# Graph convolution of layer 0 in one pass over the adjacency matrix

**Profiler page.** How to read it: one execution, slowest core, us unless ns; L and a number is a source line. 1 busy time by engine, 2 the same in 40 slices (tenths; PEclk the granted TensorE clock), 3 DMA queues, 4 the chain that set the end, 5 groups by cost and what they waited for, 6 DMA issues and landing times. The chain is left out here.

```text
span 1452.9 us, 18384 instructions; the slowest of 8 cores (1444.5 to 1452.9 us)
## 1 busy us (share of the span) xinstructions
PE 1256.4 (86%) x6545; PEld 892.5 (61%) x6545; DVE 984.7 (68%) x1963; ACT 611.9 (42%) x929; POOL 361.2 (25%) x358
## 2 busy tenths in 40 slices
PE   4689888999699975976999999989689999999963
PEld 2234334888556653964999999966555554655533
DVE  2456565755578844555999999666578867788733
ACT  3233435432143212333977777626223344433432
POOL 0000002500000080652322322010113556335541
PEclk9999999999699965997999999999579999999985
DMA  9999999520400000003999999410000000000000
GB/s 287 316 341 336 341 337 321 171 77 22 144 1 1 1 1 0 1 19 50 195 202 180 173 165 182 84 55 1 10 1 1 1 1 1 2 1 1 1 1 12
DMA packets 45644, 146.55 MB, mean 101 GB/s; under 512 B 8169, under 2 KB 18696, under 8 KB 38897
## 3 DMA queue, kind: packets, MB, share of 16 engines
q1 hardware_dynamic: 32449, 101.06, 21.6%
q0 software_dynamic: 13104, 44.31, 16.8%
HBM read 144.93 MB, written 0.43 MB: 100 GB/s over the span
## 5 line engine op out<-in xcount | busy, mean ns | idle before, releaser
L353 PE MATMUL gc_acc<-gc_cols,gc_xs 128*128 128x512 f32 x416 | 194.1, 622 | 52.1 <-DVE gc_xs L421 41.2
L2193 POOL TENSOR_TENSOR X<-X 128x624 f32<-128x624 f32 (+12 forms) x124 | 161.1, 1299 | 170.4 <-ACT X L2342 169.5
L1396 PE MATMUL ga_acc<-h_hi,ga_e_lo 128*128 128x258 f32 (+1 forms) x676 | 194.6, 288 | 7.2 <-DVE ga_e_lo L1327 5.6
L1398 PE MATMUL ga_acc<-h_hi,ga_e_hi 128*128 128x258 f32 (+1 forms) x676 | 192.7, 285 | 0.0
L1397 PE MATMUL ga_acc<-h_lo,ga_e_hi 128*128 128x258 f32 (+1 forms) x676 | 192.4, 285 | 0.0
L353 PEld LDWEIGHTS gc_acc<-gc_cols,gc_xs 128*128 128x128 f32 x416 | 80.9, 199 | 164.5 <-issue 144.9
L2342 ACT ACTIVATE X<-at_psR 128x832 f32<-128x832 f32 (+6 forms) x132 | 97.5, 738 | 144.3 <-PE at_psR L2284 71.5
L296 ACT ACTIVATE gc_junk<-gc_rows 128x3328 bf16<-128x3328 f32 x26 | 77.4, 2977 | 137.2 <-DMA gc_rows<-in_adj 137.2
L1396 PEld LDWEIGHTS ga_acc<-h_hi,ga_e_lo 128*128 128x128 f32 (+1 forms) x676 | 129.1, 191 | 9.6 <-DVE ga_e_lo L1327 6.5
L1397 PEld LDWEIGHTS ga_acc<-h_lo,ga_e_hi 128*128 128x128 f32 (+1 forms) x676 | 129.3, 191 | 0.0
L1398 PEld LDWEIGHTS ga_acc<-h_hi,ga_e_hi 128*128 128x128 f32 (+1 forms) x676 | 129.0, 191 | 0.0
(11 more groups left out here) (353 smaller groups left out, 2367.6 us busy)
## 6 DMA issues: line engine op xcount, KB each, us to landing
gc_rows<-in_adj SPq DMA_DIRECT2D x26, 1664.0 KB, 16.5
ga_ring<-in_adj_blocks POOLq DMA_DIRECT2D x78, 512.0 KB, 7.9
gc_cols<-in_adjT SPq DMA_DIRECT2D x26, 1024.0 KB, 19.3
gc_ring<-in_adjT SPq DMA_DIRECT2D x26, 512.0 KB, 12.8
gc_ring<-in_adjT SPq DMA_DIRECT2D x13, 256.0 KB, 2.8
ga_ring<-in_adj_tail POOLq DMA_DIRECT2D x13, 256.0 KB, 6.9
hy_win<-in_in_wT SPq DMA_DIRECT2D x1, 2336.0 KB
X<-in_x SPq DMA_DIRECT2D x1, 1408.0 KB
```

The source lines that it names most:

```text
L353: ins = pe.matmul(acc[:, b, c, :], xs[:, t, c * P:(c + 1) * P], cols[:, t % COLS, b * BLK:(b + 1) * BLK], start=(t == 0), stop=(t == NT - 1))
L1396: pe.matmul(to, lo, h_hi[0:r, 2 * k + j, :], start=(k + j == 0), stop=False)
L1398: ins = pe.matmul(to, hi, h_hi[0:r, 2 * k + j, :], start=False, stop=last)
L2193: eng.tensor_tensor(to, to, got, ALU.add).then_inc(done, 1)
```

**Timings so far.**

- time, median of 3 runs: 1455.28 us (1451.27 to 1500.04)
- the profiled execution: 1454.58 us, span 1452.9 us
- last matmul of the sweep: about 246.2 us
- last token's moments, end of the stage's work: 368.1 us
- first instruction of the next stage: 369.7 us
- DMA over the span: 146.55 MB

**Reference program.**

```python
x = x + _L0_gnn_ref(_layernorm(x, axis=-1), adj, L0_gnn_W, L0_gnn_b)

D = jnp.sum(adj, axis=1)
d_inv_sqrt = jnp.power(D + 1e-09, -0.5)
adj_norm = adj * d_inv_sqrt[:, None] * d_inv_sqrt[None, :]
h = adj_norm @ x
out = h @ W.T + b
return jax.nn.relu(out)
```

**Change tried.** The columns are parted differently: two blocks of 512 with fp32 matmuls, a third (early block 2) with split halves, all three accumulated over the whole sweep in six banks. The other 1792 columns (three blocks and the tail) are taken in 28 units: a unit is one of the four late column blocks over a chunk of four row tiles (the last chunk has two). From step 4 on, one unit is multiplied per step into the two banks left, and its partial sum is added to `late` in SBUF (the first chunk's is copied by ScalarE, later ones are added by VectorE). Units 21 to 27 come after the sweep, with three projections after each and the rest at the end. The scaled tokens are kept in rings (4 tiles whole, 10 tiles of halves) in place of all 26. The lower halves of the tokens move from GpSimd to VectorE, and the moments of the result from VectorE's batch statistics to sums on ScalarE. The row maximum is taken in two halves.

```diff
-SWEEP = 4 * BLK
+WIDE_EARLY = 3 * BLK
+GCN_CHUNKS = [4, 4, 4, 4, 4, 4, 2]
+GCN_FIRST = [sum(GCN_CHUNKS[:g]) for g in range(len(GCN_CHUNKS) + 1)]
+GCN_UNITS = [(g, b) for g in range(len(GCN_CHUNKS)) for b in range(4)]
+GCN_LATE = [(b * BLK, BLK if b < 3 else TAIL) for b in range(4)]
+LATE_COLS = NP - WIDE_EARLY
+GCN_AFTER = {s: [s - 4] for s in range(4, 24)} | {24: [20]}
+GCN_END = [(21, range(0, 3)), (22, range(3, 6)), (23, range(6, 9)), (24, range(9, 12)), (25, range(12, 15)),
+           (26, range(15, 18)), (27, range(18, NT))]
...
+    ROWS, COLS, RAW, HALF, XS, XR = 3, 4, 2, 2, 4, 10
-        xs = m.sb("gc_xs", [P, NT, DM])
-        ring = m.sb("gc_ring", [P, PAIRS, 2, BLK])
+        c_hi = m.sb("gc_c_hi", [P, 2, BLK], F32R)
+        c_lo = m.sb("gc_c_lo", [P, 2, BLK], F32R)
+        raw = m.sb("gc_raw", [P, RAW, 4, BLK])
+        u_hi = m.sb("gc_u_hi", [P, HALF, 4, BLK], F32R)
+        u_lo = m.sb("gc_u_lo", [P, HALF, 4, BLK], F32R)
+        xs = m.sb("gc_xs", [P, XS, DM])
+        xs_hi = m.sb("gc_xs_hi", [P, XR, DM], F32R)
+        xs_lo = m.sb("gc_xs_lo", [P, XR, DM], F32R)
+        late = m.sb("gc_late", [P, DC, LATE_COLS])
...
+                def load_unit(n):
+                    g, b = GCN_UNITS[n]
+                    k0, k1, w = GCN_FIRST[g] // 2, GCN_FIRST[g + 1] // 2, GCN_LATE[b][1]
+                    src = adj_blocks[3 + b, k0:k1] if b < 3 else adj_tail[k0:k1]
+                    if n >= RAW:
+                        sp.wait_ge(u_lo_ready, 2 * (n - RAW + 1))
+                    for k in range(k1 - k0):
+                        ins = sp.dma_start(raw[:, n % RAW, 2 * k:2 * k + 2, 0:w], src[k]
+                                           ).then_inc(raw_loaded[n % RAW], 16)
...
+                for s in range(NT):
+                    if s + 3 < NT:
+                        load_rows(s + 3)
+                    if s + 3 < NT:
+                        load_cols(s + 3)
+                    if s == 8:
                         sp.dma_start(w_sb[:, :, :], wT.rearrange("(c p) o -> p c o", p=P)).then_inc(w_loaded, 16)
                         sp.dma_start(b_sb[:, :], row_on_all(bias)).then_inc(w_loaded, 16)
-                for n, k, i in TURN:
-                    c0, w = LATE[n]
-                    if n:
-                        sp.wait_ge(r_lo_ready, i - PAIRS + 1)
-                    sp.dma_start(ring[:, k, :, 0:w], src[:, k, :, c0:c0 + w]).then_inc(late_loaded[k], 16)
+                    if s >= 2:
+                        load_unit(s - 2)
+                for n in range(NT - 2, LAST_UNIT):
+                    load_unit(n)
...
-                pool.wait_ge(block_full, 4)
-                for t in range(NT):
-                    pool.wait_ge(x_hi_ready, t + 1)
-                    pool.tensor_tensor(xs_lo[:, t, :], xs[:, t, :], xs_hi[:, t, :].bitcast(F32),
-                                       ALU.subtract).then_inc(x_lo_ready, 1)
...
+                def unit_high(n, half):
+                    w = GCN_LATE[GCN_UNITS[n][1]][1]
+                    pairs = [GCN_CHUNKS[GCN_UNITS[v][0]] // 2 for v in range(n % RAW, n + 1, RAW)]
+                    if half == 0:
+                        act.wait_ge(raw_loaded[n % RAW], 16 * sum(pairs))
+                        if n >= HALF:
+                            act.wait_ge(unit_full, 2 * (n - HALF + 1))
+                    js = halves(n)[half]
+                    act.activation(u_hi[:, n % HALF, js, 0:w], raw[:, n % RAW, js, 0:w],
+                                   ACT.Copy).then_inc(u_hi_ready, 1)
...
+                def sums(t):
+                    act.wait_ge(x_done, t + 1)
+                    if t:
+                        act.wait_ge(x_summed, 2 * t - 1)
+                    act.activation(scrap[:, 0, :], X[:, t, :], ACT.Copy, accum_out=total[:, t:t + 1]).then_inc(x_summed, 1)
+                    if t:
+                        act.wait_ge(x_summed, 2 * t)
+                    act.activation(scrap[:, 1, :], X[:, t, :], ACT.Square,
+                                   accum_out=square[:, t:t + 1]).then_inc(x_summed, 1)
...
+                for s in range(NT - 1):
+                    n = s - 3
+                    cols_high(s + 1)
+                    if s + 2 < NT:
+                        square_root(s + 2)
+                    if 0 <= n:
+                        unit_high(n, 0)
+                    if 1 <= n <= 4:
+                        take_first(n - 1)
+                    if s + 3 < NT:
+                        row_sum(s + 3)
+                    if 0 <= n:
+                        unit_high(n, 1)
+                    if s + 2 < NT:
+                        tokens_high(s + 2)
+                act.wait_ge(max_ready, 2 * NT)
...
+                for n, tokens in GCN_END:
+                    if 23 <= n + 2 < LAST_UNIT:
+                        for half in range(2):
+                            unit_high(n + 2, half)
+                    for t in tokens:
+                        if t:
+                            sums(t - 1)
+                sums(NT - 1)
+                def early(t):
...
+                    def whole(b, c):
+                        return pe.matmul(acc[:, b, c, :], xs[:, t % XS, c * P:(c + 1) * P],
+                                         cols[:, t % COLS, b * BLK:(b + 1) * BLK], start=first, stop=last)
+                    def split(c):
+                        hi, lo = c_hi[:, t % 2, :], c_lo[:, t % 2, :]
+                        x_hi, x_lo = xs_hi[:, t % XR, c * P:(c + 1) * P], xs_lo[:, t % XR, c * P:(c + 1) * P]
+                        pe.matmul(acc[:, 2, c, :], x_hi, lo, start=first, stop=False)
+                        pe.matmul(acc[:, 2, c, :], x_lo, hi, start=False, stop=False)
+                        return pe.matmul(acc[:, 2, c, :], x_hi, hi, start=False, stop=last)
...
+                    pe.wait_ge(c_lo_ready, t + 1)
+                    pe.wait_ge(x_lo_ready, t + 1)
+                    for c in range(DC):
+                        ins = split(c)
...
+                def unit(n):
+                    g, b = GCN_UNITS[n]
+                    w = GCN_LATE[b][1]
+                    parts = halves(n)
+                    pe.wait_ge(x_lo_ready, GCN_FIRST[g + 1])
+                    for c in range(DC):
+                        if n:
+                            pe.wait_ge(unit_taken, 2 * (n - 1) + c + 1)
+                        for half, js in enumerate(parts):
+                            if c == 0:
+                                pe.wait_ge(u_lo_ready, 2 * n + half + 1)
+                            for j in range(js.start, js.stop):
+                                t = GCN_FIRST[g] + j
+                                hi, lo, to = u_hi[:, n % HALF, j, 0:w], u_lo[:, n % HALF, j, 0:w], acc[:, 3, c, 0:w]
+                                x_hi, x_lo = xs_hi[:, t % XR, c * P:(c + 1) * P], xs_lo[:, t % XR, c * P:(c + 1) * P]
+                                pe.matmul(to, x_hi, lo, start=j == 0, stop=False)
+                                pe.matmul(to, x_lo, hi, start=False, stop=False)
+                                ins = pe.matmul(to, x_hi, hi, start=False, stop=j == parts[1].stop - 1)
+                        ins.then_inc(unit_full, 1)
...
+                for s in range(NT):
+                    early(s)
+                    for n in GCN_AFTER.get(s, []):
+                        unit(n)
+                for n, tokens in GCN_END:
+                    unit(n)
+                    for t in tokens:
+                        project(t)
...
+                def unit_low(n, half):
+                    w, js = GCN_LATE[GCN_UNITS[n][1]][1], halves(n)[half]
+                    dve.wait_ge(u_hi_ready, 2 * n + half + 1)
+                    if n >= HALF:
+                        dve.wait_ge(unit_full, 2 * (n - HALF + 1))
+                    dve.tensor_tensor(u_lo[:, n % HALF, js, 0:w], raw[:, n % RAW, js, 0:w], u_hi[:, n % HALF, js, 0:w].bitcast(F32),
+                                      ALU.subtract).then_inc(u_lo_ready, 1)
+                def take(n):
+                    c0, w = GCN_LATE[GCN_UNITS[n][1]]
+                    for c in range(DC):
+                        dve.wait_ge(unit_full, 2 * n + c + 1)
+                        if n < 8:
+                            dve.wait_ge(unit_taken, 2 * 4)
+                        dve.tensor_tensor(late[:, c, c0:c0 + w], late[:, c, c0:c0 + w], acc[:, 3, c, 0:w],
+                                          ALU.add).then_inc(unit_taken, 1)
...
+                for s in range(NT - 1):
+                    n = s - 3
+                    if n >= 5:
+                        take(n - 1)
+                    if s + 2 < NT:
+                        degree(s + 2)
+                    cols_low(s + 1)
+                    if s + 2 < NT:
+                        scaled(s + 2)
+                    if s + 2 < len(STATS_IN):
+                        statistics(STATS_IN[s + 2])
+                    if n >= 0:
+                        unit_low(n, 0)
+                    if s + 2 < NT:
```

(222 more changed lines are left out.)

106 lines of the change are left out of this document (20 added, 86 removed).

**Forecast.** Transfers bind the sweep, then TensorE; late products move under the stream. First steps to 58 us, 228 us of unit steps, 5 us last tile, 53 us behind: stage end near 344 us, kernel 1431 us, range 1408 to 1450 us.

**Effect.** Run time went up by 1.6%.

| | before | after |
|---|---|---|
| time, median | 1455.28 us (1477.66 with a later run beside the kernel after) | 1472.86 us (1471.44 to 1489.31, 4 runs) |
| last fp32 matmul of the sweep starts, median of the 8 cores | 243.2 us | 320.4 us |
| first instruction of the next stage, median of the 8 cores | 367.2 us | 385.1 us |
| from there to the end, by core | 1078 to 1083 us | 1075 to 1082 us |

The ratio is 1.0163, 95% interval [1.009, 1.0236]: the kernel became slower, by 13 to 34 us. The stage grew by 17.9 us in the profiled executions, which lies inside the interval, and the stages behind it did not move. Inside the stage the sweep grew by 77 us and what follows it shrank from 124 to 65 us.

A forecast was written before the change was run, and what follows sets the result against it.

The forecast's parts named there:

- The bound before: Kernel before: transfers bind the sweep, 339 GB/s from 120 to 180 us; then TensorE alone binds until 368.1 us.
- The work of each engine per step: Sweep step with a 512-column unit: TensorE 10.5 us, DMA 10.4 us at 339 GB/s, VectorE near 10 us.
- The step: Sweep steps carrying a unit: 11.4 us for 16 wide ones, 9.1 us for 5 narrow ones, 228 us in all.
- blank allowance: Wide sweep step: 11.4 us taken, as three engines near 10.5 us, released by each other, will not overlap fully.
- case for a slower kernel: Sweep step: TensorE's unit, addition, next lower halves in sequence, about 14.5 us; kernel about 1500 us; slower by over 2% 0.05.
- The start: Sweep's first four steps, before those that carry a unit: they end near 58 us.
- What follows the sweep: Behind the sweep: seven units, about 24 us of matmuls, and 26 projections, 23 us; with waits 53 us.
- the last tile: End of the sweep: the last tile adds 5 us, and the sweep ends near 291 us.
- forecast end of the stage: End of the changed stage: near 344 us instead of 368.1 us, 24 us less.

**Why the prediction was wrong.**

**The main cause.** The prediction said 1431 us, and the kernel became slower (1472.9 us, ratio 1.0163 to before). The sweep's step is a closed ring of waits through ScalarE, VectorE and TensorE, 5.4 + 1.6 + 4.4 + 1.0 = 12.4 us (ScalarE's root and upper halves with a row sum among them, VectorE's lower halves, 18 matmuls, addition and degree), while no engine and not the DMA is full (TensorE 52, VectorE 42, ScalarE 27 of 60 us, DMA 284 to 313 GB/s). Moving only the row sum, 3 us on ScalarE, to the end of its step took the wide step to 11.1 us, the sweep's last fp32 matmul from 320.4 to 289.6 us and the kernel to a ratio of 0.991 to before, from slower to faster. Moving the additions of the partial sums on VectorE behind the next tile's small operations instead, with ScalarE's order left as it was, did nearly the same (293.2 us, 0.9925). Taking 1.7 us per step from VectorE outside the ring, by a shorter row maximum, did nothing (320.1 us).

**The bound before, right.** It was said that the sweep is bound by its stream and the rest by TensorE, and that the new work would fit under the stream. The kernel with the row sum last runs the stream at 336 GB/s with all of it, so there was room.

**The work of each engine per step, right.** It was put at 10.5 us for TensorE, 10.4 us for the DMA and near 10 us for VectorE. A matmul of split halves adds 0.228 us at full clock where 0.225 was said, an fp32 one 0.86 us (two records 0.43 us apart) where 0.93 was said, and an addition from PSUM took 0.69 us where 0.7 was said. VectorE was busy 9.0 to 9.1 us in a wide step.

**The step, the term that failed.** The prediction took 11.4 us for a wide step (a unit of 512 columns, 16 of the 21 steps) as a blank allowance above 10.5, without following which instruction waits for which in the programs' order. Two of the three wide steps of a chunk took 12.4 us and one mostly 14.0; a narrow one took 8.8 where 9.1 was said. On core 0 the 21 steps took about 250 us in place of 228, in the median of the cores 248. The ring's 1.0 us above the allowance is 16 us of that over 16 wide steps; the longer steps at half clock add 1.6 us four or five times. The prediction's case for a slower kernel had named a ring (unit, addition, lower halves) at 14.5 us, but left out ScalarE, and slower by over 2% got a chance of 0.05. The ratio did stay within 2%, which had got 0.55, but on the slower side, and the time is outside the range of 1408 to 1450 us.

**The start.** The first of the 21 steps was put at 58 us. Counted where VectorE begins it, it began at 67 to 72 us, about 12 us more (TensorE began its matmuls of this step at 62 to 67 us). In the first steps VectorE waits for the tokens' upper half, which ScalarE takes only behind the next row sum: 4.0, 6.6 and 10.8 us on core 2. By the program the rows' buffer is free only after that, and the stream falls back (279 GB/s from 20 to 60 us on core 2). That the order of ScalarE is to blame here as well was only read from the trace. The run with the row sum last doesn't settle it: the first two tiles keep the old order in it, and its first such step began 3 us earlier on core 0 (67.0 in place of 70.1 us).

**What follows the sweep.** It was put at 53 us from the last matmul of the sweep; it took about 61.5 us, 8.5 us more. The work was sized well (47 us of TensorE said, 50 us busy on core 2). The waits were not. These are the two that matter here, in the kernel after on core 2 from 329 to 391 us:

```profile
DVE gc_u_lo L552 <- ACT gc_u_hi L340: 19.7, 5, 7.0
...
PE gc_acc L479 <- DVE gc_xs L571: 9.2, 5, 2.2
```

TensorE projects three tokens behind each unit, and the third waits for the first one's buffer. VectorE waits for upper halves that ScalarE takes behind the sums of the last tokens. This part is read from the trace, not tested; all four edited kernels took 63 to 66 us from the last fp32 matmul's start to the next stage, as the kernel after did.

Together, in medians of the cores: 12 us at the start and 20 in the 21 steps, less 1 in the last tile, are 31 us at the sweep's end (322 us where 291 was said). With the 8.5 behind it they make the 40 us between the forecast end of the stage, 344 us, and the measured 384 us.

**The other half of the change**, the third early block split into halves, neither brought nor cost much: with this block multiplied whole in fp32, as the first two are, a wide step stayed at 12.4 us and the stage ended 5.7 us earlier. The drops of the clock (below), which this kernel doesn't have in its sweep, had cost 6 to 8 us.

**What to carry to other kernels.**

When three resources are each put near a step's length, don't add an allowance: write down each engine's order for one step, follow the waits round until they close, and sum the ring. An operation that nobody waits for in this step goes last in its engine's queue, since ahead of the awaited ones it is in the ring with its whole length. If a trace shows every engine at half to nine tenths and waits in a circle, change the order before the amount of work.

**What the runs showed of the hardware.**

In the kernel after the TensorE clock fell four or five times on each of the eight cores between 130 and 300 us, mostly once in four steps. Core 2, stretches of 2 us (start:end, length, then busy us of TensorE, its weight loads, VectorE, ScalarE and GpSimd, TensorE clock, DMA share, GB/s):

```profile
199.00:201.00 2.00, 1.34 (x6) 0.76 (x5) 0.81 (x3) 2.00 (x5) 0.00 (x0) 1.00 0.61 229
201.00:203.00 2.00, 0.80 (x3) 0.66 (x4) 2.00 (x3) 0.07 (x1) 0.00 (x0) 0.88 0.00 0
203.00:205.00 2.00, 2.00 (x6) 1.63 (x5) 1.04 (x2) 0.00 (x0) 0.00 (x0) 0.50 0.64 100
205.00:207.00 2.00, 2.00 (x8) 1.55 (x7) 0.59 (x1) 0.00 (x0) 0.00 (x0) 0.76 1.08 405
```

The first two matmuls behind the wait, on the same core:

```profile
202.20 0.53 PE L459 MATMUL gc_acc<-gc_u_lo,gc_xs_hi 128*128 128x512 f32 x1 [1.86 <-DVE gc_u_lo L552]
202.54 0.62 PE L460 MATMUL gc_acc<-gc_u_hi,gc_xs_lo 128*128 128x512 f32 x1
```

TensorE had been idle for 1.86 us ahead of 202.2 us. Then the granted clock went to its half (1.2 of 2.4 GHz) for about 3.4 us, eight matmuls stood 0.43 us apart in place of 0.23, and the step took 14.0 us in place of 12.4. The Trainium skill, "TensorE: Matmul & The Clock Gate", section "What's actually happening", describes the two levels and says that activity releases the throttle; the trace agrees on both, since the clock came back while matmuls followed each other without a gap.

Each of the falls of the kernel after in this stretch came 0.1 to 1.3 us behind a wait of 1.8 to 2.0 us. Of three wide steps in a row one has a wait of 1.57 us and two have 1.86 or more, and mostly only one of these two was followed by a fall. With the third block whole, where the wait was 1.2 to 1.5 us in wide steps, the clock stayed at 1.00 from 100 to 290 us on all eight cores. So it did with the row sum last, where the wait was mostly 0.58 us; there a single wait of 2.93 us on core 7 passed without a fall. The falls went together with the long waits; what decides which of them is followed by one isn't shown. As far as that goes, a short wait can cost twice: 1.9 us in waiting and, once a chunk, 1.6 us in clock.
